# First layer 0, first layer 1 and six groups of layer 2 as whole fp32 tiles, weight splits on GpSimd

**Profile.** How to read it: one execution, slowest core, us unless ns; L and a number is a source line. 1 busy time by engine, 2 the same in 40 slices (tenths; PEclk the granted TensorE clock), 3 DMA queues, 4 the chain that set the end, 5 groups by cost and what they waited for, 6 DMA issues and landing times. The chain is left out here.

```text
span 584.6 us, 7790 instructions
## 1 busy us (share of the span) xinstructions
PE 563.7 (96%) x2048; PEld 384.5 (66%) x2048; DVE 546.4 (93%) x513; ACT 409.0 (70%) x543; POOL 525.8 (90%) x324
## 2 busy tenths in 40 slices
PE   8788799999999999999999999999999999999986
PEld 3455467666767667676667767676766766666654
DVE  5697899999999999999999999999999999999972
ACT  3468577695867768586776869676786967677662
POOL 1285799999999999999999999999999999999984
PEclk9788999999999999999999999999999999999999
DMA  8982798291946739193764919376481927540001
GB/s 349 419 320 85 284 426 297 89 363 58 334 163 243 259 115 358 40 347 144 263 239 143 355 42 342 123 283 219 169 333 68 341 95 278 206 145 1 1 0 36
DMA packets 20270, 122.40 MB, mean 209 GB/s; under 512 B 2336, under 2 KB 2976, under 8 KB 7840
## 3 DMA queue, kind: packets, MB, share of 16 engines
q1 hardware_dynamic: 20256, 122.24, 55.9%
HBM read 121.70 MB, written 0.52 MB: 209 GB/s over the span
## 5 line engine op out<-in xcount | busy, mean ns | idle before, releaser
L589 POOL TENSOR_TENSOR zl<-z,zh 128x512 fp32r<-128x512 f32 (+1 forms) x288 | 486.7, 1725 | 50.2 <-ACT zh L484 49.7
L685 PE MATMUL acc<-zh,wh 128*128 128x512 f32 x576 | 299.8, 524 | 14.4 <-POOL zl L589 12.9
L484 ACT ACTIVATE zh<-z 128x512 fp32r<-128x512 f32 (+1 forms) x288 | 227.9, 797 | 119.5 <-DVE z L375 103.6
L375 DVE TENSOR_TENSOR z<-xb,h_in 128x1024 f32<-128x1024 f32 x256 | 302.6, 1213 | 5.0 <-issue 4.5
L685 PE MATMUL acc<-zl,wh 128*128 128x512 f32 x560 | 221.8, 396 | 0.0
L685 PE MATMUL acc<-zh,wl 128*128 128x512 f32 x528 | 209.0, 396 | 0.0
L685 PE MATMUL acc<-z,wn 128*128 128x512 f32 x352 | 181.2, 596 | 0.0
L685 PEld LDWEIGHTS acc<-zh,wh 128*128 128x128 f32 x576 | 109.2, 190 | 90.6 <-issue 46.8
L685 PEld LDWEIGHTS acc<-zh,wl 128*128 128x128 f32 x528 | 100.0, 189 | 56.0 <-issue 42.3
L685 PEld LDWEIGHTS acc<-zl,wh 128*128 128x128 f32 x560 | 105.6, 189 | 24.5
L484 ACT ACTIVATE zh<-zv 128x1024 fp32r<-128x1024 f32 x96 | 91.7, 955 | 34.2 <-DVE zv L375 31.9
(11 more groups left out here) (28 smaller groups left out, 58.9 us busy)
## 6 DMA issues: line engine op xcount, KB each, us to landing
xb<-in_x_rows SPq DMA_DIRECT2D x80, 1024.0 KB, 6.1
xr<-in_xr_rows SPq DMA_DIRECT2D x15, 1024.0 KB, 5.4
xr<-in_xr_rows SPq DMA_DIRECT2D x16, 768.0 KB, 4.5
x<-in_x_rows SPq DMA_DIRECT2D x16, 256.0 KB, 3.2
xb<-in_w SPq DMA_DIRECT2D x2, 1280.0 KB, 15.4
xr<-in_xr_rows SPq DMA_DIRECT2D x2, 512.0 KB, 5.1
out<-z SPq DMA_DIRECT2D x1, 512.0 KB, 2.9
xb<-in_w0a SPq DMA_DIRECT2D x1, 448.0 KB, 4.5
```

Of the source, the lines that this page charges most:

```text
L375: dve.tensor_tensor(to, xs[0:rw, t0:t0 + n, :], h[layer][0:rw, :].unsqueeze(1).to_broadcast([rw, n, B]), ALU.mult).then_inc(z_made, 1)
L484: act.activation(zh[0:rw, zh_at(slot):zh_at(slot) + k, :], src, ACT.Copy).then_inc(zh_ready, 1)
L589: pool.tensor_tensor(zl[0:rw, slot, 0:p, :], z[0:rw, slot, 0:p, :], hi.bitcast(F32), ALU.subtract).then_inc(pool_split, 1)
L685: mm = pe.matmul(acc[layer][:], w, zz, start=first and k == order[0] and m == 0, stop=last and k == order[-1] and m == len(terms) - 1)
```

**Starting point.**

- time, median of 3 runs: 587.65 us (585.69 to 587.94)
- profiled execution: its time, its span: 586.57 us, 584.6 us
- PE busy: 563.7 us (96%)
- VectorE (DVE) busy: 546.4 us (93%)
- GpSimd (POOL) busy: 525.8 us (90%)
- ScalarE (ACT) busy: 409.0 us (70%)
- mean granted clock of PE: 0.987 of full speed

**Task.**

```python
h = x                                          # (512, 39, 16)
for i, (W, b) in enumerate(zip(Ws, bs)):       # 128 outputs each
    z = einsum('bfd,bgd->bfgd', x, h)          # all products of a field and a hidden row
    cur = relu(einsum('bfgd,fgl->bld', z, W.reshape(39, Fk, 128)) + b)
    h, direct = cur[:, :64], cur[:, 64:]       # the last layer: direct = cur
outs.append(direct)                            # of each layer
return concatenate(outs, axis=1).sum(-1)       # (512, 256)
```

**Modification.** In iterations -1 and 0 a group whose weights are still in the staging area (`from_stage`: first layer 0, first layer 1, first six groups of layer 2) has mix (0, 0, n): its products are made whole and PE multiplies them with the fp32 weights in the staging area. ScalarE rounds all weights and copies layer 0's native tile; GpSimd does every weight remainder, in its own queue. Weights 1 and 2 are loaded in two parts each, the native copies later, and the loads of the second chunk's x wait for the staging area's readers.

```diff
+def from_stage(i, s):
+    return isinstance(i, int) and (i < 0 or (i == 0 and STEPS[s][0] > 0))
+
+def mix(i, s):
+    layer, g, _ = STEPS[s]
+    return (0, 0, tiles_of(layer, g)) if from_stage(i, s) else MIX[layer][g]
...
# SyncE, loads of the second chunk's x
-                    if first:
-                        split = 1 if g < TAIL else 2
-                        sp.wait_ge(w_split[split], W_PARTS[split])
+                    if first and q == 0:
+                        sp.wait_ge(w0_native, sum(ly == 0 for ly, _ in NATIVE))
+                        sp.wait_ge(w_split[0], W_PARTS[0])
+                        sp.wait_ge(group_used, groups_over(-1, C_LAST))
+                    elif first and q < 3:
+                        sp.wait_ge(w_split[1], W_PARTS[1])
+                        sp.wait_ge(group_used, groups_over(0, A_LAST))
+                    elif first:
+                        sp.wait_ge(w_split[2], W_PARTS[2] if q > 3 else W2_TAIL_PARTS)
+                        sp.wait_ge(group_used, groups_over(0, STEP[2, TAIL - 1] if q > 3 else A_LAST))
...
# VectorE, start: split_weights, split_first, split_second are gone
+            for s in range(first + 1, first + 4):
+                make(-1, s, 1)
...
# ScalarE, iteration 0
-                    if number and i == 0 and s in W2_STAGED:
-                        stage_second(W2_STAGED.index(s))
+                    if number and i == 0 and s == STEP[2, 0]:
+                        act.wait_ge(w2_in, 16 * len(W2_HALVES))
+                        round_weights(2, W2_ORDER)
...
# GpSimd
-            for s in steps_of(-1):
-                split_products(-1, s)
+            split_weights(0, range(4), 0)
+            split_weights(1, [g for t0, t1 in W1_HALVES for g in ORDER if t0 <= GROUP * g < t1], SPLIT_GROUPS[0])
             iteration(0)
+            split_weights(2, W2_ORDER, SPLIT_GROUPS[0] + SPLIT_GROUPS[1])
...
# TensorE
+                if from_stage(i, s):
+                    if layer == 0:
+                        pe.wait_ge(w0_folded, 1 if g == 0 else 2)
+                    elif layer == 1:
+                        pe.wait_ge(w1_in[GROUP * g >= W1_HALVES[1][0]], 16)
+                    else:
+                        pe.wait_ge(w2_in, 16 * len(W2_HALVES))
...
+                    if from_stage(i, s):
+                        d = Q if (layer, t) == (0, 6) else H if layer and t == HALF else P
+                        terms = [(stage[0:d, stage_at(layer, t), :], z[0:d, slot, k, :])]
...
-            stay_busy(8)
+            stay_busy(5)
             iteration(-1)
-            stay_busy(4)
+            stay_busy(3)
             iteration(0)
+            pe.wait_ge(w_split[1], W_PARTS[1])
             pe.wait_ge(w_split[2], W_PARTS[2])
+            pe.wait_ge(wn_in, 16 * 2)
```

More of the change, by code:

```diff
@@ L70, in steps_of, with tiles_of @@
     return [s for s, (_, _, off) in enumerate(STEPS) if 0 <= i + off < D]
+def tiles_of(layer, g):
+    return min(GROUP, TILES[layer] - GROUP * g)
+def from_stage(i, s):
[3 more added lines that the diff above has]
+    return (0, 0, tiles_of(layer, g)) if from_stage(i, s) else MIX[layer][g]
 def tally(counts):
@@ L78, in tally @@
         for s in steps_of(i):
-            total += counts(*MIX[STEPS[s][0]][STEPS[s][1]])
+            total += counts(*mix(i, s))
             at[i, s] = total
@@ L103, in zh_at @@
     return slot // 2 * 3 + slot % 2 * 2
-def tiles_of(layer, g):
-    return min(GROUP, TILES[layer] - GROUP * g)
 SPLIT, NATIVE = {}, {}
@@ L118, with stage_at @@
         _to[_layer, _t] = len(_to)
-W2_STAGED = [STEP[0, 3], STEP[2, 1], STEP[2, 2], STEP[2, 4], STEP[2, 5]]
-W2_SPLIT = [STEP[2, 0], STEP[2, 2], STEP[2, 3], STEP[2, 5], None]
-W1_EARLY, W1_AFTER = ORDER[0:6], [ORDER[6:8], ORDER[8:10]]
 NATIVE_OF = {layer: [t for ly, t in NATIVE if ly == layer] for layer in MIX}
-W_LOADS = 2
 SPLIT_GROUPS = {layer: sum(v + p > 0 for v, p, _ in MIX[layer]) for layer in MIX}
+W2_TAIL_PARTS = TILES[2] // GROUP - TAIL + 1
 W_PARTS = {layer: SPLIT_GROUPS[layer] + (layer > 0) for layer in MIX}
[L132 to L143, removed]
+WIDE = XLOAD * GROUP
+W1_HALVES = [(0, 2 * WIDE), (2 * WIDE, TILES[1])]
+W2_HALVES = [(0, GROUP * TAIL), (GROUP * TAIL, TILES[2])]
+STAGED = WIDE * (B // L)
+def stage_at(layer, t):
+    if layer < 2:
+        return (2 + layer) * TILES[0] + t
+    return 4 * STAGED + t if t < GROUP * TAIL else 3 * STAGED + t - GROUP * TAIL
+assert stage_at(1, TILES[1]) <= 3 * STAGED >= stage_at(0, 0) + STAGED
+W2_ORDER = [*ORDER[TAIL:], *ORDER[:TAIL]]
 def pair_rows():
@@ L218, in cin_kernel @@
         stage = xb[1][:].rearrange("p t (a l) -> p (t a) l", l=L)
-        stage_at = {0: 2 * TILES[0], 1: 3 * TILES[0], 2: B // L * (2 * TAIL)}
-        assert stage_at[1] + TILES[1] <= stage_at[2] <= B // L * TILES[1] - TILES[2]
         x_in = [[sem(f"x_in{k}_{g}") for g in range(5)] for k in range(2)]
@@ L226, in cin_kernel @@
         x3_ready = sem("x3_ready")
-        w0_in, w_in = sem("w0_in"), {1: sem("w1_in"), 2: sem("w2_in")}
+        w0_in, w1_in, w2_in, wn_in = sem("w0_in"), [sem(f"w1_in{k}") for k in range(2)], sem("w2_in"), sem("wn_in")
         bias_in, ident_in = sem("bias_in"), sem("ident_in")
@@ L240, in cin_kernel @@
         turned, out_ready, out_done = sem("turned"), sem("out_ready"), sem("out_done")
-        def w2_bank(chunk):
-            return acc[1] if chunk else acc[2]
         block = ctx.enter_context(nc.Block())
@@ L265, in iteration @@
                 first, last = (i == 0, i == D - 2) if isinstance(i, int) else (False, False)
-                if not last:
+                if not (first or last):
                     sp.wait_ge(x3_ready, i + 2)
@@ L283, in iteration, with load_weights, load_native @@
                         load_shifted(i + 2, q)
-            def load_weights(layer, w, w_native):
+            def load_weights(layer, w, t0, t1, landed):
+                at = stage_at(layer, t0)
+                sp.dma_start(stage[:, at:at + t1 - t0, :], w[:, t0:t1, :]).then_inc(landed, 16)
+            def load_native(layer, w_native):
                 at, n = NATIVE[layer, NATIVE_OF[layer][0]], len(NATIVE_OF[layer])
                 assert [NATIVE[layer, t] for t in NATIVE_OF[layer]] == list(range(at, at + n))
-                sp.dma_start(stage[:, stage_at[layer]:stage_at[layer] + TILES[layer], :], w).then_inc(w_in[layer], 16)
-                sp.dma_start(wn[:, at:at + n, :], w_native).then_inc(w_in[layer], 16)
+                sp.dma_start(wn[:, at:at + n, :], w_native).then_inc(wn_in, 16)
             load_x3(0)
@@ L296, in _ @@
             load_shifted(0, 1)
-            load_weights(1, w1, w1n)
             sp.dma_start(bias[:], b).then_inc(bias_in, 16)
-            for q in range(3):
+            load_weights(1, w1, *W1_HALVES[0], w1_in[0])
+            for q in range(2):
                 load_x(0, 0, q)
+            load_weights(1, w1, *W1_HALVES[1], w1_in[1])
+            load_x(0, 0, 2)
             sp.wait_ge(x3_ready, 1)
@@ L307, in _ @@
                 load_shifted(1, q)
-            load_weights(2, w2, w2n)
+            sp.wait_ge(x3_ready, 2)
+            load_x3(2)
+            for t0, t1 in W2_HALVES:
+                load_weights(2, w2, t0, t1, w2_in)
+            load_native(1, w1n)
+            load_native(2, w2n)
             sp.dma_start(ident[:], ident_dram).then_inc(ident_in, 16)
@@ L322, in _ @@
         def _(dve):
[L323 to L344, removed]
             def make(i, s, par):
                 layer, g, off = STEPS[s]
-                v, _, _ = MIX[layer][g]
+                v, _, _ = mix(i, s)
                 rw, n, slot = P, tiles_of(layer, g), slot_of(i, s)
@@ L390, in split @@
                                   ALU.subtract).then_inc(vect_split, 1)
[L392 to L399, removed]
             def iteration(i, par):
@@ L404, in iteration @@
                 for s in steps_of(i):
-                    if isinstance(i, int) and i == 0 and s in W2_SPLIT:
-                        split_second(W2_SPLIT.index(s))
                     make(i, s, par)
@@ L409, in iteration @@
                         split(i, waiting)
[L410 to L416, removed]
+                    waiting = s if mix(i, s)[0] else None
                 if waiting is not None:
                     split(i, waiting)
-                if isinstance(i, int) and i == 0:
-                    split_second(4)
             dve.memset(sum01[:], 0.0).then_inc(added01, 1)
             dve.memset(sum2[:], 0.0).then_inc(added2, 1)
-            folded, first = stage_at[0], STEP[0, 0]
+            folded, first = stage_at(0, 0), STEP[0, 0]
             make(-1, first, 1)
             dve.wait_ge(w0_in, 32)
-            for t0, t1 in ((0, 2 * GROUP), (2 * GROUP, TILES[0])):
+            for t0, t1 in ((0, GROUP), (GROUP, TILES[0])):
                 dve.tensor_tensor(stage[:, folded + t0:folded + t1, :], stage[:, t0:t1, :],
```

(73 more changed lines are left out.)

**Outcome.** The kernel now needs 2.7% less time.

The kernel takes 571.08 us (median of 4 runs, 570.78 to 572.1) for 587.31 us before (4 runs): ratio 0.9734, 95% interval 0.9718 to 0.9751, a gain of 14.6 to 16.6 us (16.2 by the medians alone).

The account below looks back on a forecast made before the run. PE, VectorE and GpSimd were taken as level in steady work, so only the start counts: second chunk's layer 1 at 51 instead of 65 us on PE, less a 1 to 2 us clock spell, gains 13.5: 574 us, range 569 to 580.

Parts of the forecast that it names:

- What counts is how early the second chunk's layer 1 begins; whatever is won there is kept: Start of the kernel: an earlier second chunk's layer 1 (about 51 instead of 65 us on PE) should be kept to the end.
- The splits stand in the way; whole tiles make PE continuous: Start: PE waits on GpSimd (11.9 us in 8 waits) and weight splitting holds VectorE; 39 tiles without splits make PE continuous.
- Whole tiles cost PE some 6 us more, 0.87 for 0.70 us a tile: 39 whole tiles at the start: two PE instructions each, about 0.87 us against 0.70 for three split passes, some 6 us more.
- The sum: Start, step by step: fold ends near 8.5, layer 1 runs 18 to 35.5, second chunk at 51 on PE, 45 on VectorE.
- one low-clock spell of PE would cost 1 to 2 us: PE at the start: one spell of low clock, as seen after each longer idle, would cost 1 to 2 us.
- what the forecast feared most: GpSimd's weight splits and waiting loads delay second chunk some 14 us or more, PE half clock: about 589 us; chance 0.03.

**Why the prediction was right, and where it was short.**

**The main cause.** The change brings VectorE to the second chunk earlier, and everything behind that point keeps its length. In eight profiled kernels the stretch from VectorE's first layer 1 product of the second chunk to the transposes at the end lasted 516.9 to 517.6 us, while that product itself moved between 45.22 and 61.35 us. Before, it came 53.61 us after the start of the weight fold (the sum of W0's two parts, VectorE's first work on weights); after, 37.79: 15.8 us, and the measured gain is 14.6 to 16.6. Shown by intervention: with VectorE's products of the first layer 2 held up by 6.7 us of fills (writes of zeros that serve nothing), the time rose from 571.08 to 577.53 us.

**"What counts is how early the second chunk's layer 1 begins; whatever is won there is kept."** Right, to 0.7 us. The forecast left open which engine carries it. VectorE does: the same fills cost 6.45 us (from the fold VectorE came 6.78 later), though PE had followed VectorE by 4.7 us. PE's busy share, 98% after the change, does not tell this: with the fills PE still shows 97%. On another use of that figure the Trainium skill says in "Trainium Kernel Development and Optimization" (Performance Expectations) that matmul busy time is a bad metric for how close a kernel is to roofline, because matmuls are pipelined.

**"The splits stand in the way; whole tiles make PE continuous."** Right in what it says of PE; of its worth, part was run and part is argued. PE's waits for GpSimd's product remainders up to 80 us fell from 11.9 us in 8 waits to 0.2 us in one (total us, times, longest; before, then after):

```profile
PE acc L685 <- POOL zl L589: 11.9, 8, 2.6
...
PE acc L665 <- POOL zl L565: 0.2, 1, 0.2
```

Counted from the fold, the 15.8 us divide in the two traces as follows. 7.8 were won up to PE's start of layer 1 (25.93 before, 19.29 after). 2.6 were won in layer 1 (19.86 us for 17.23). 5.4 were won from PE's start of the second chunk's layer 0 to VectorE's arrival at its layer 1: 15.56 us before, from the line below to 61.35, and 10.15 after, from 36.52 to 46.67.

```profile
45.79 0.40 PE L685 MATMUL acc<-zh,wh 128*128 128x512 f32 x1
```

With the first layer 1 alone split again, PE stood idle for 5.09 us ahead of it and the kernel took 575.46 us; with the first layer 0 alone split again, layer 1 started 3.1 us later from the fold and the kernel took 573.47. By their profiles these two cost 3.8 and 2.6 us of the 15.8, if such costs may be added. Both kept the weight splits on GpSimd, so neither tells what that move alone is worth, and no run put back layer 2's splits or the old order of the loads. The last 5.4 us are therefore argued: in that stretch VectorE had waited 2.4 us for layer 2's rounded weights (0.38 and 2.03) and split them itself, which took some 2.5 us by its rows.

**"Whole tiles cost PE some 6 us more, 0.87 for 0.70 us a tile."** The price held: 0.86 us a tile (17.23 us for twenty). The 1.02 us that the forecast gives to each of the two instructions is the time of the pair; one takes 0.60. By the rows of before, 9 of the 39 tiles were native already (whole fp32 matmuls), so 30 tiles at 0.16 make some 5 us, an estimate. The Trainium skill ("FP8 and Floating Point Precision", TensorE Precision Notes) gives true fp32 four passes of the array; a split pass here repeats every 0.23 us, so the trace shows 3.7 of them. In layer 1 the extra work was not a loss: split again, its 15 split and 5 native tiles would take some 14.8 us at these prices, an estimate, and took 16.92, with 0.6 us of waits for GpSimd and the first passes 0.43 us apart, at half clock.

**The sum.** The forecast of PE's times was close at each step (forecast, then measured): end of the fold 8.5 and 10.04, end of layer 0 15 and 16.4, layer 1 from 18 to 35.5 and from 19.29 to 36.52, layer 0 again 4.6 and 4.96, layer 2 10.5 and 9.89, second chunk 51 and 51.37 on PE, 45 and 46.67 on VectorE. The fold, which by its row had ended at 8.90 before and not at 8.5, was held by its load in this execution, and the steps behind it carry most of that delay of 1.5 us until layer 2, 0.6 us shorter than forecast, gives part of it back. GpSimd's weight splits, put at under 50, ended at 46.2.

**Where it was short.** The gain was put at 13.5 us and was 16.2 by the medians. The term that failed is "one low-clock spell of PE would cost 1 to 2 us": none came, the granted clock is 1.00 throughout the start. The change's own three filling matmuls, which only keep PE busy, cover 2.84 us of the wait ahead of layer 1. Without them layer 1 took 20.77 us for 17.80 at a clock of 0.92 and 0.74, and VectorE's arrival moved by 2.5 us in the profiled execution, the slowest of its four; by the medians the kernel took 1.4 us more, within the noise. So there was a spell to be had, at the forecast price or somewhat above, but this kernel does not have it. The rest lies in whose arrival counts. The forecast's own times give 14 us on PE (65 less 51) and 16.35 on VectorE (61.35 less 45); its 13.5 lies between what the two leave when the spell is taken off. From the fold, PE's start of the second chunk's layer 1 moved by 14.72 us and VectorE's by 15.82, and VectorE's is the one that counts. The forecast had seen why the two differ, the 1.5 us that PE still waited for GpSimd behind that start before, and did not add them; after, PE's list has no wait there. The fold in the profiled execution of after started 1.14 us later than in that of before, which hides as much of the gain in the two traces (14.68 us from 61.35 to 46.67).

**What was not the cause.** That VectorE has 13.5 us less to do in all (busy 546.4 before, 532.9 after) looks like the gain and is not: with 6.7 us of fills put where VectorE waits anyway, nearly all ahead of the first and the second relu, the kernel took 570.96 us for 571.08. Nor is VectorE free to make up for PE: with layer 1 started 6.6 us later from the fold by eight more filling matmuls, VectorE only waited longer (7.95 for 2.86 us), and the time rose to 576.97. So the order is PE up to the end of the first layer 1, then VectorE without a gap. Nor did what the forecast feared most come: GpSimd's last weight part ended at 46.2 us and its next product waited 3.55 us for ScalarE, and VectorE waited for no load from 39.04 us into the second chunk.

```profile
42.03 4.19 POOL L552 TENSOR_TENSOR wl<-xb,wh 128x128 fp32r<-128x128 f32 x8
49.77 1.28 POOL L565 TENSOR_TENSOR zl<-z,zh 128x512 fp32r<-128x512 f32 x1 [3.55 <-ACT zh L448]
```

**What to carry to other kernels.**

Look for the point from which the time to the end is constant, and measure every change by how far it moves that point; here one subtraction in each trace gave what the timed runs gave, within 2 us in every kernel. Work taken off a full engine pays only behind its last wait: the same 6.7 us of fills were free ahead of a wait and cost 6.45 behind it. Preparation for the loop's faster form need not stand ahead of the first use: a slower form without preparation (0.86 for 0.70 us a tile) was the faster start in both layers where the split form was put back by itself, though another order of the preparation might lose less than the 3.8 and 2.6 us that it cost there.

**What the runs showed of the hardware.**

- The load of the second half of W0, issued in the same place in every kernel, released the fold between 7.29 and 9.04 us after the start in eight profiled executions. That spread of 1.75 us is more than some of the effects looked for, and it reaches the end: between the kernel after and the one with fills in VectorE's gaps the fold differed by 1.59 us and the transposes at the end by 1.74. Distances from the fold are free of it.
- PE's clock after a wait: idle for 5.09 us ahead of the split layer 1, it ran the next passes 0.43 us apart, where 0.23 is usual, about half of full speed (1.2 for 2.4 GHz; the granted clock was 0.83 from 20 to 30 us); idle for 2.90 us without the filling matmuls, it was granted 0.92 and then 0.74 of full speed. With fills between layer 2's products PE waited five times for up to 0.56 us and then for 1.41 us, and its clock stayed at 1.00.
